# Two graph layers on eight cores: K and the first pieces of x^T rounded and split by contraction block, y summed in opened banks, masks in another bank, new orders

## The edit

K's rounding (ScalarE) and its rest (VectorE) are each two operations, one for each block of 128 of the contraction, and so are the rounding and the rest of x^T's pieces 0 and 1. For piece 1 VectorE rounds the first row tile and GpSimd the second. Two matmuls on zeros open the banks of y's first two pairs, so that every real product of these pairs accumulates, and the products come by contraction block. ScalarE takes |x| of piece 0 ahead of K's rounding. VectorE still takes K's largest magnitude first, but spreads it later. The sums behind the row masks go to the bank of the magnitude sums and are placed between the products of y. Ten warm-up matmuls are left of 17. All later lists have new orders of the same operations.

```diff
 
     PAD = 16
-    WARM_UPS = 17
+    WARM_UPS = 10
+    HALVED = 2
     assert T == 8 and PER == 2 and FT == 2
 
...
-        warm = sb("warm", [P, 2 * P], fp16)
+        warm = sb("warm", [P, 4 * P], fp16)
...
-        mask_ps = y_sum_ps[:, 8:8 + T]
+        mask_ps = sum_ps[:, COLUMNS:COLUMNS + T]
...
+            def xt_round_half(k):
+                pool.wait_ge(xt_loaded[0], 16)
+                nc.gpsimd.tensor_scalar(xt_r[:, 0, k], xt_in[:, 0, k], 1.0, 1.0, ALU.mult, ALU.mult).then_inc(xr_ready, 1)
+
+            def xt_round_second(k):
+                pool.wait_ge(xt_loaded[1], 16)
+                nc.gpsimd.tensor_scalar(xt_r[:, 1, k, P:2 * P], xt_in[:, 1, k, P:2 * P], 1.0, 1.0, ALU.mult, ALU.mult).then_inc(xr_ready, 1)
+
             def xt_round(p):
                 pool.wait_ge(xt_loaded[p], 16)
                 nc.gpsimd.tensor_scalar(xt_r[:, p], xt_in[:, p], 1.0, 1.0, ALU.mult, ALU.mult).then_inc(xr_ready, 1)
 
-            xt_round(0)
-            xt_round(1)
+            xt_round_half(0)
+            xt_round_half(1)
+            xt_round_second(0)
+            xt_round_second(1)
             xt_round(2)
             xt_round(3)
             adj_high(1)
             adj_high(2)
             adj_high(3)
+            adj_high(4)
             norm0(0)
-            adj_high(4)
             adj_high(5)
             norm0(1)
             adj_high(6)
+            norm0(2)
             adj_high(7)
-            norm0(2)
             norm0(3)
+            adj_high(0)
             norm0(4)
-            adj_high(0)
             norm0(5)
             norm0(6)
             norm0(7)
 
         @block.tensor
         def _(pe):
+            def open_y(p):
+
+                nc.tensor.matmul(y_banks[p][:], warm[:, 0:P], warm[:], start=True, stop=False)
+
+            def project_y_half(p, k):
+                for t in range(PER):
+                    if p == 0:
+                        pe.wait_ge(xr_ready, k + 1)
+                        pe.wait_ge(kr_ready, k + 1)
+                    elif t == 0:
+                        pe.wait_ge(xr_first_ready, k + 1)
+                    else:
+                        pe.wait_ge(xr_ready, FT + k + 1)
+                    nc.tensor.matmul(y_pair(p)[:, t], xt_r[:, p, k, t * P:(t + 1) * P], k_r[:, k], start=False, stop=False)
+                if p == 0:
+                    pe.wait_ge(xrest_ready, k + 1)
+                    for t in range(PER):
+                        nc.tensor.matmul(y_pair(p)[:, t], xt_rest[:, p, k, t * P:(t + 1) * P], k_r[:, k], start=False, stop=False)
+                    pe.wait_ge(krest_ready, k + 1)
+                for t in range(PER):
+                    last = nc.tensor.matmul(y_pair(p)[:, t], xt_r[:, p, k, t * P:(t + 1) * P], k_rest[:, k], start=False,
+                                            stop=(p == 0 and k == FT - 1 and t == PER - 1))
+                if p > 0:
+                    pe.wait_ge(xrest_ready, FT + k + 1)
+                    for t in range(PER):
+                        last = nc.tensor.matmul(y_pair(p)[:, t], xt_rest[:, p, k, t * P:(t + 1) * P], k_r[:, k], start=False,
+                                                stop=(k == FT - 1 and t == PER - 1))
+                if k == FT - 1:
+                    last.then_inc(y_done, 1)
+
             def project_y_heads(p, t):
                 at = slice(t * P, (t + 1) * P)
-                pe.wait_ge(xr_ready, p + 1)
-                if p == 0:
-                    pe.wait_ge(kr_ready, 1)
+                pe.wait_ge(xr_ready, HALVED * FT + p - HALVED + 1)
                 for k in range(FT):
                     nc.tensor.matmul(y_pair(p)[:, t], xt_r[:, p, k, at], k_r[:, k], start=(k == 0), stop=False)
-                if p == 0:
-                    pe.wait_ge(krest_ready, 1)
                 for k in range(FT):
                     nc.tensor.matmul(y_pair(p)[:, t], xt_r[:, p, k, at], k_rest[:, k], start=False, stop=False)
 
             def project_y_rests(p, t):
                 at = slice(t * P, (t + 1) * P)
-                pe.wait_ge(xrest_ready, p + 1)
+                pe.wait_ge(xrest_ready, HALVED * FT + p - HALVED + 1)
                 for k in range(FT):
                     last = nc.tensor.matmul(y_pair(p)[:, t], xt_rest[:, p, k, at], k_r[:, k], start=False, stop=(k == FT - 1))
                 if t == PER - 1:
@@ -255,8 +293,7 @@
             def sum_rows(i):
                 pe.wait_ge(abs_ready, i // PER + 1)
                 if i == 0:
-
-                    pe.wait_ge(ys_ready, 1)
+                    pe.wait_ge(consts, 4)
                 for k in range(FT):
                     last = nc.tensor.matmul(col(mask_ps, i), xt_abs[:, i // PER, k, i % PER * P:(i % PER + 1) * P], ones[:, 0:1],
                                             start=(k == 0), stop=(k == FT - 1))
@@ -274,6 +311,9 @@
                 pe.wait_ge(mag_ready[c] if c < T else w_mag_ready, 1)
                 if c in BEFORE:
                     pe.wait_ge(scale_ready[BEFORE[c]], 1)
+                else:
+                    pe.wait_ge(masked_ready, 1)
+                    pe.wait_ge(kept0_ready, 1)
                 nc.tensor.matmul(col(sum_ps, c), down[:], col(mag, c), start=True, stop=True).then_inc(sum_done[c], 1)
 
             def adj_block(part, i, k):
@@ -294,8 +334,7 @@
                 if first == 0:
                     pe.wait_ge(adjh_ready, i)
                     if i == 1:
-                        pe.wait_ge(masked_ready, 1)
-                        pe.wait_ge(kept0_ready, 1)
+                        pe.wait_ge(ys_ready, 1)
                     if i == 2:
                         pe.wait_ge(pre0_first, 1)
                         pe.wait_ge(xup_ready, 1)
@@ -359,8 +398,8 @@
 
             def transpose_x(i):
 
+                pe.wait_ge(ident_ready, 1)
                 pe.wait_ge(xt_loaded[i // PER], 16)
-                pe.wait_ge(ident_ready, 1)
                 for k in range(FT):
                     last = nc.tensor.transpose(x_ps[:, i, k * P:(k + 1) * P], xt_in[:, i // PER, k, i % PER * P:(i % PER + 1) * P], ident[:])
                 last.then_inc(xtr_done, 1)
...
 
             pe.wait_ge(warm_ready, 1)
             for _ in range(WARM_UPS):
-                nc.tensor.matmul(agg_ps[2][:, 0:2 * P], warm[:, 0:P], warm[:], start=True, stop=True)
+                nc.tensor.matmul(agg_ps[2][:, 0:2 * P], warm[:, 0:P], warm[:, 0:2 * P], start=True, stop=True)
+            for p in range(HALVED):
+                open_y(p)
             transpose_x(0)
             transpose_x(1)
-            project_y_heads(0, 0)
-            project_y_rests(0, 0)
-            project_y_heads(0, 1)
-            project_y_rests(0, 1)
-            project_y_heads(1, 0)
-            project_y_rests(1, 0)
-            project_y_heads(1, 1)
-            project_y_rests(1, 1)
+            project_y_half(0, 0)
+            project_y_half(0, 1)
+            sum_rows(0)
+            sum_rows(1)
+            project_y_half(1, 0)
+            project_y_half(1, 1)
+            sum_rows(2)
+            sum_x(0)
+            sum_x(1)
             project_y_heads(2, 0)
+            sum_x(2)
             project_y_rests(2, 0)
             project_y_heads(2, 1)
-            sum_x(0)
-            sum_x(1)
-            sum_x(2)
+            sum_rows(3)
             sum_x(3)
+            sum_rows(4)
+            sum_rows(5)
             end_sum_x()
+            sum_rows(6)
             project_y_rests(2, 1)
             project_y_heads(3, 0)
+            sum_rows(7)
             project_y_rests(3, 0)
             project_y_heads(3, 1)
+            aggregate_plain(0, 1)
             project_y_rests(3, 1)
-            aggregate_plain(0, 2)
-            sum_rows(0)
-            sum_rows(1)
-            sum_rows(2)
-            sum_rows(3)
-            sum_rows(4)
...
+            aggregate_plain(1, 3)
             sum_magnitudes(1)
-            aggregate_plain(2, 6)
-            high_y_high(1, 0, 4)
-            aggregate_plain(6, 8)
+            aggregate_plain(3, 7)
+            high_y_high(1, 0, 8)
             sum_magnitudes(2)
-            high_y_high(1, 4, 8)
             high_y_low(1, 0, 2)
+            aggregate_plain(7, 8)
+            high_y_low(1, 2, 6)
             sum_magnitudes(3)
-            high_y_low(1, 2, 8)
             low_y_high(1, 0, 4)
-            high_y_high(2, 0, 2)
-            low_y_high(1, 4, 6)
-            high_y_high(2, 2, 6)
-            low_y_high(1, 6, 8)
+            high_y_low(1, 6, 8)
...
-            def round_k():
+            def round_k(k):
                 act.wait_ge(k_loaded, 16)
-                nc.scalar.activation(k_r[:], k_in[:], ACT.Copy).then_inc(kr_ready, 1)
+                nc.scalar.activation(k_r[:, k], k_in[:, k], ACT.Copy).then_inc(kr_ready, 1)
 
             act.wait_ge(consts, 2)
             nc.scalar.activation(root_first[:], eps1[:], ACT.Sqrt)
-            round_k()
             abs_x(0)
+            round_k(0)
+            round_k(1)
             abs_x(1)
```

(323 more changed lines are left out.)

38 lines of the change are left out of this document (6 added, 32 removed).

## The computation

```python
# for each batch element b; x is (1024, 256), adj is (1024, 1024), K is (256, 256), W is (256, 512)
y    = ...                                   # the kernel forms x @ K first, then adj @ y
out  = relu(adj @ x @ K) * (row of x has a nonzero)
x1   = layernorm(x + out)
agg  = (adj @ x1) / max(adj.sum(-1), 1e-6)
out1 = relu(concat([x1, agg]) @ W.T)
res  = layernorm(x1 + out1)
```

## The kernel as it stood

| | us |
|---|---|
| time, median of 3 runs | 76.21 (75.09 to 77.67) |
| the profiled execution, its own time | 74.72 |
| span of its slowest core, first to last instruction | 72.9 |
| spans of the eight cores | 72.0 to 72.9 |
| TensorE busy | 65.9 (90%) |
| VectorE busy | 53.6 (73%) |
| ScalarE busy | 35.5 (49%) |
| GpSimd busy | 20.0 (27%) |

### Profiler output for the unedited kernel

How to read it: one execution, slowest core, us unless ns; L and a number is a source line. 1 busy time by engine, 2 the same in 40 slices (tenths; PEclk the granted TensorE clock), 3 DMA queues, 4 the chain that set the end, 5 groups by cost and what they waited for, 6 DMA issues and landing times.

```text
span 72.9 us, 1604 instructions; the slowest of 8 cores (72.0 to 72.9 us)
## 1 busy us (share of the span) xinstructions
PE 65.9 (90%) x571; PEld 52.5 (72%) x571; DVE 53.6 (73%) x175; ACT 35.5 (49%) x83; POOL 20.0 (27%) x35
## 2 busy tenths in 40 slices
PE   4995899999999999999999999999999999999400
PEld 3663899888888888568587556676479888899300
DVE  0009758999899989999799997350224999999950
ACT  5209284999762599972267454551512022311110
POOL 5122640060936237469727041300000000000000
PEclk9999999999999999999999999999999999999999
DMA  0698899999999940040030230613000000028322
GB/s 0 186 240 261 290 310 319 301 312 373 344 310 364 298 55 4 4 80 1 0 72 15 59 70 9 123 27 66 0 0 0 0 9 0 0 90 202 142 74 72
DMA packets 7095, 9.27 MB, mean 127 GB/s; under 512 B 4656, under 2 KB 4912, under 8 KB 6960
## 3 DMA queue, kind: packets, MB, share of 16 engines
q1 hardware_dynamic: 6544, 9.05, 41.4%
q10 hardware_dynamic: 544, 0.13, 3.1%
HBM read 7.08 MB, written 1.05 MB: 111 GB/s over the span
## 4 chain that ended last, share of the span: by engine, by line
PE 53%; DVE 23%; POOL 7%; DMA 6%; issue 6%; ACT 1%; SPq 1%; DVEq 0%; POOLq 0%
DVE adj_l L720 7%; DMA k_in<-k 6%; PE agg_ps L289 5%; POOL adj_h L201 4%; PE agg_ps L311 4%; PE agg_ps L345 3%; PE agg_ps L344 3%; PE agg_ps L346 3%; PE uz_ps L377 3%; PE uz_ps L384 3%; PE uz_ps L378 3%; PE sum_ps L344 3%; PE sum_ps L346 2%; PE sum_ps L345 2%; DVE pre L733 2%
## 5 line engine op out<-in xcount | busy, mean ns | idle before, releaser
L201 POOL TENSOR_SCALAR adj_h<-adj_in,scale 128x1024 f16<-128x1024 f32 x8 | 10.2, 1282 | 12.2 <-DVE scale L704 12.2
L598 ACT ACTIVATE std<-moments,eps 128x1 f32<-128x1 f32 x16 | 4.7, 292 | 14.2 <-DVE moments L747 14.1
L720 DVE SCALAR_TENSOR_TENSOR adj_l<-adj_in,scale,adj_h 128x1024 f16<-128x1024 f32 x8 | 10.9, 1358 | 0.0
L323 PE MATMUL agg_ps<-y_h,adj_l 128*128 128x257 f16 x56 | 8.7, 274 | 0.0
L311 PE MATMUL agg_ps<-y_h,adj_h 128*128 128x257 f16 x56 | 8.5, 273 | 0.0
L317 PE MATMUL agg_ps<-y_l,adj_h 128*128 128x256 f16 x56 | 8.4, 271 | 0.0
L555 ACT ACTIVATE adj_l<-adj_in 128x1025 bf16<-128x1025 f32 x8 | 8.4, 1048 | 0.1
L206 POOL TENSOR_SCALAR x<-pre,less_mean,rstd 128x256 f32<-128x256 f32 x8 | 5.5, 688 | 9.0 <-DVE rstd L766 6.8
L784 DVE SCALAR_TENSOR_TENSOR z_l<-uz_ps,z_h 128x256 f16<-128x256 f32 x8 | 3.4, 421 | 6.2 <-ACT z_h L613 6.1
L345 PE MATMUL agg_ps<-z_l,adj_h 128*128 128x256 f16 x24 | 6.5, 273 | 0.0
L344 PE MATMUL agg_ps<-z_h,adj_h 128*128 128x256 f16 x24 | 6.5, 273 | 0.0
(11 more groups left out here) (126 smaller groups left out, 164.1 us busy)
## 6 DMA issues: line engine op xcount, KB each, us to landing
adj_in<-adjt SPq DMA_DIRECT2D x8, 512.0 KB, 12.7
xt_in<-xt SPq DMA_DIRECT2D x4, 256.0 KB, 5.3
x_in<-x SPq DMA_DIRECT2D x1, 1024.0 KB, 16.3
w_in<-w SPq DMA_DIRECT2D x1, 512.0 KB, 12.1
out<-res SPq DMA_DIRECT2D x1, 512.0 KB, 4.0
k_in<-k SPq DMA_DIRECT2D x1, 256.0 KB, 4.1
out<-res SPq DMA_DIRECT2D x1, 256.0 KB, 2.5
out<-res SPq DMA_DIRECT2D x2, 128.0 KB, 2.0
```

What stands on the lines that cost most here:

```text
L201: nc.gpsimd.tensor_scalar(adj_h[:, i], adj_in[:, i, 0:N], col(scale, i), 1.0, ALU.mult, ALU.mult).then_inc(adjh_ready, 1)
L323: last = nc.tensor.matmul(agg_ps[i % 3][:, 0:F + 1], adj_block(adj_l, i, k), y_h[:, k, 0:F + 1], start=False, stop=(k == T - 1))
L720: nc.vector.scalar_tensor_tensor(adj_l[:, i, 0:N], adj_in[:, i, 0:N], col(scale, i), adj_h[:, i], ALU.mult, ALU.subtract).then_inc(adjl_re ...
```

## Forecast, written ahead of the run

TensorE was taken to bound the kernel from about 7.5 us; reaching the adj tiles 0.8 us earlier, not all kept because VectorE's list advances only some 0.4, gave 0.7 us off the end: likeliest 75.3 us, range 74.0 to 76.9.

## Timing with the edit

The edit cost 1.7% of the run time.

The changed kernel takes 76.66 us (median of 20 runs, 75.75 to 78.36), and 1.017 times the kernel before run beside it, with a 95% interval of 1.012 to 1.023: it is slower by about 1.3 us. The ratio and all means over several runs leave out the slow runs, in which cores of one die took longer at a lower clock, so the ratio isn't that of the two medians (76.66 us and, for the kernel before in 20 runs, 76.23).

What follows compares the result with a forecast made beforehand.

Steps and rivals of the forecast that it cites:

- the sign: Whole kernel: faster, 0.7 us off the end, about 1%; faster by over 2% 0.24, within 2% 0.63.
- The new orders can win or lose a few tenths.: Middle of the kernel, VectorE as full as TensorE: reordered lists gain or lose a few tenths of a us.
- TensorE comes about 0.8 us earlier to the adj tiles.: Start: first product near 5.8 us, pair 0 through near 7.75 instead of 8.7, mask sums filling holes worth 0.1.
- The rival of the prediction, fewer zeros: Start: 3,584 zero columns instead of 4,352; y at 1.2 GHz or TensorE starved, about 77.8 us; slower by over 2% 0.13.

## Looking back

### Why the prediction was wrong

It forecast 75.3 us, with 0.7 us taken off the end (76.21 less 0.7 would be 75.5); the change made the kernel about 1.3 us slower, 76.66 us. That 76.66 lies inside its range, 74.0 to 76.9 us, is luck: the sign was wrong, and neither of the two steps below came out.

**The main cause.** In the new lists ScalarE sums the magnitudes of adj tile 6 too late. TensorE comes to that sum at about 29.3 us on core 6, and waits 0.9 us for it on every core. The sum stands behind the start of the first transpose, on which ScalarE spends 1.28 us. It stood there before too; but the transpose is of x1's first tile, and ScalarE now comes to that tile 2.8 us later (24.82 us and not 22.01 in the mean of eight cores), because VectorE takes an adj tile and ScalarE the rounding of W, 1.15 us, ahead of the two steps that x1's tile waits for. With the sums of tiles 5 and 6 moved ahead in ScalarE's list alone, that wait was gone on all cores, though x1's first tile came as late (25.21 us), and the mean span of the cores fell from 73.6 to 72.65 us in the profiles; 0.3 us of that is an earlier start of that execution. With 14 warm-up matmuls as well it was 72.73 over ten runs, where the changed kernel had 73.65 over 13 and the kernel before 72.35.

**"The new orders can win or lose a few tenths."** This is the step that failed. From the first fp16 product of adj to the first product by W the changed kernel took 13.67 us in the mean of eight cores, where it was 12.79 with one block of 0.44 us more to do: 1.3 us are lost. On core 6, 1.06 us of it lie at that wait, by the start times around it, and another 0.2 us before adj tile 2, whose bank is free only when VectorE has added x's first tile to it, at 20.32 to 20.74 us. The prediction read VectorE's 9.59 busy us of 10, took the middle for a matter of VectorE's load, and gave the orders a size without a row for it. What mattered was the place of one sum in ScalarE's list: what stands in front of it (the transpose's start, 1.28 us in a row of the kernel before too), and when the operand of that comes.

**"TensorE comes about 0.8 us earlier to the adj tiles."** This failed as well: it came no earlier. What the step said of the engines' order was right: the first product began 0.56 us after K landed and not 0.78, and VectorE's half-size subtractions began 0.33 us apart, at 5.67, 6.00, 6.33 and 6.67 us on core 6. Two things took the gain. The first is the pace. Two products were put at 0.24 us, the pace of the higher level of TensorE's clock, 2.4 GHz; in six of the eight cores three to eight pairs took 0.43 us or more, which is 1.2 GHz for 256 columns. That is 0.19 us for a pair, and 24 such pairs on eight cores, where there were 7, are 0.4 us for a core. The second is x^T, which the step left out: on four cores its second piece landed only at 7.2 to 7.8 us, VectorE waited 0.95 to 1.48 us for it, and one of these cores had no slow pair and still began the third piece at 10.29 us. Where the new start was cleared of most slow pairs, by 14 warm-up matmuls in place of 10, its third piece began only 0.2 us ahead of the kernel before. There, the zeros themselves kept TensorE from the first product until 1.03 us after K's rounding began, where it was 0.57 with 10.

**The rival of the prediction, fewer zeros.** It named the lower clock, and gave a slowdown of over 2% a chance of 0.13. The mechanism is real. The kernel before with 10 warm-up matmuls in place of 17, and no other change, took 1.025 times as long, with up to 12 pairs at the lower level on a core before 12 us, and on core 0 still one at 12.54. The changed kernel had fewer such pairs, 24 on eight cores against 64; its two wide zero products may stand in for some of the missing ones, which wasn't tried by itself. Four more warm-up matmuls brought the new start alone from 75.65 to 75.27 us, and nothing that shows on top of the moved sums. The Trainium skill, page "TensorE: Matmul & The Clock Gate", section "Back-to-back issue gap", puts the gap between isolated matmuls at columns over 1.2 GHz cold, and at columns over 2.4 GHz and 2.5 ns warm; for 256 columns that is, as an estimate, 0.213 and 0.109 us. These runs agree at the lower level, with 0.215 us; at the higher, y's products took about 0.12 us and the fp16 products 0.11.

**The parts put together.** The start alone, with the old lists behind it, had a mean span 0.47 us above the kernel before (72.82 against 72.35); with 14 warm-up matmuls, 0.17. The changed kernel has 1.30 more than the kernel before (73.65, timed apart from it). The lists behind the start therefore cost about 0.8, close to the 0.9 that moving the sums gave back. The intervals of the times agree with that order but are too wide to weigh each part; the spans of eight cores in each run do that. Another 0.25 us lies outside the spans: in every run of a kernel with the new start the time is 1.99 to 2.11 us above the longest span, and in every run of one with the old start 1.74 to 1.87. An added semaphore doesn't cause it (1.77, in one execution), and its cause is open. That the late x1 tile, and not only the place of the sum, costs time wasn't tried by itself.

### What to carry to other kernels

When lists are reordered, walk down the list of the engine that bounds the kernel, and for each operand ask where its producer now stands in its own list, what stands ahead of it, and when the operands of that come. Look hardest at an instruction that starts a DMA: one sum stood behind a 1.28 us issue in both lists, and became late when the tile that the issue waits for came 2.8 us later. Zero matmuls ahead of the first real ones set the pace of these; they are cut only after the pace of the first products has been read, core by core, and where they are added, it is read as well whether they end before the first operand lands. The mean span of all cores in each run settles differences of half a microsecond that medians of the slowest core leave open.

### What the runs showed of the hardware

The lower level of TensorE's clock can outlast unbroken work: with 10 warm-up matmuls core 0 of the kernel before ran pairs of products at 0.43 us from 8.27 us on without a wait, and still at 12.54. The cores of one execution differ: one of them had no slow pair at all while another had 12. So do executions of the same start with 10 warm-up matmuls: 24, 18 and 10 slow pairs on eight cores in three profiles, so one profile doesn't give the size of that loss. The granted clock stood at 1.00 in stretches at either pace.
